# Silu experts: route and dispatch tokens in two halves, seven places for loaded rows

## The edit

- The routing is done for tiles 0 to 3 and then for tiles 4 to 7: logits, choice of experts, counts and slot numbers. Each half has its own PSUM bank.
- VectorE routes the first half after the low parts of the first half of the normalised input, and then does the low parts of the second half and its routing.
- GpSimd sends all six rounds of the first half (24 indirect DMAs), then all six rounds of the second half (24 more). The load of the rows of expert n still waits for all eight DMAs of round n.
- TensorE makes the counts of the first half before the shared expert's first projection and those of the second half after it.
- The ring of loaded rows has seven places and not six. One semaphore is folded into another, which shifts its counts.

```diff
-    WRING, XRING, YRING = 4, 6, 6
+    WRING, XRING, YRING = 4, 7, 6
...
+                def logits(h):
+                    norm.wait(pe, "full_done", DC * (h + 1))
+                    for i in tiles_of(h):
+                        for c in range(DC):
+                            last = nc.tensor.matmul(ps[:, h, i % HALF * EXP1:(i % HALF + 1) * EXP1], norm.full[:, c, i * P:(i + 1) * P],
+                                                    router[:, c, :], start=c == 0, stop=c == DC - 1)
+                    last.then_inc(ranked, 1)
+
+                def ranks(h):
+                    pe.wait_ge(routed, choice(h))
+                    for i in tiles_of(h):
+                        for j in range(i + 1):
+                            last = nc.tensor.matmul(ps[:, h, i % HALF * EXP1:(i % HALF + 1) * EXP1],
+                                                    before_b[:, :] if j == i else ones_b[:, :],
+                                                    chosen[:, j, PAD:], start=j == 0, stop=j == i)
+                    last.then_inc(ranked, 1)
+
+                for h in range(NB):
+                    logits(h)
+                ranks(0)
                 pe.wait_ge(net.shared1_split, 2)
                 for k, rows in enumerate(SHARED_TILES):
...
                     else:
-                        pe.wait_ge(routed, 1)
-                        for i in range(TT):
-                            for j in range(i + 1):
-                                last = nc.tensor.matmul(ps[:, 1, i * EXP1:(i + 1) * EXP1], before_b[:, :] if j == i else ones_b[:, :],
-                                                        chosen[:, j, PAD:], start=j == 0, stop=j == i)
-                        last.then_inc(ranked, 1)
+                        ranks(1)
+                        norm.wait_parts(pe)
                         project(4, k, rows, SU)
...
-                def dispatch(k):
-                    for i in range(TT):
+                def dispatch(h, k):
+                    for i in tiles_of(h):
                         nc.gpsimd.indirect_dma_start(out=net.slots, out_offset=bass.IndirectOffsetOnAxis(ap=slot_of[:, i, k:k + 1], axis=0),
...
-                pool.wait_ge(routed, 2)
                 pool.wait_ge(net.slots_empty, 16 * (EXP1 // 8) + 16 * (KV - 1))
-                for k in range(TOP1):
-                    dispatch(k)
+                for h in range(NB):
+                    pool.wait_ge(routed, places(h))
+                    for k in range(TOP1):
+                        dispatch(h, k)
...
+                def route(h):
+                    part, tiles = slice(h * HALF, (h + 1) * HALF), tiles_of(h)
+                    shown = ps[:, h, 0:HALF * EXP1].rearrange("p (i e) -> p i e", e=EXP1)
+                    dve.wait_ge(ranked, logits_full(h))
+                    link(nc.vector.tensor_copy(logit[:, part, 0:EXP1], shown))
+                    for i in tiles:
+                        last = nc.vector.max(best[:, i, :], logit[:, i, 0:EXP1])
+                    link(last)
...
+                    dve.wait_ge(routed, choice(h))
+                    link(nc.vector.tensor_tensor(below[:, 0, part, PAD:], chosen[:, part, PAD - 1:-1], chosen[:, part, PAD - 2:-2], ALU.add))
+                    for n in range(1, 5):
+                        old, back = below[:, (n - 1) % 2, part, :], 1 << n
+                        link(nc.vector.tensor_tensor(below[:, n % 2, part, PAD:], old[:, :, PAD:], old[:, :, PAD - back:-back], ALU.add))
...
+                    nc.vector.scalar_tensor_tensor(slot_of[:, part, :], found_at[:, part, :], -1.0, miss[:, part, :], ALU.add, ALU.add)\
+                        .then_inc(routed, 1)
+
+                norm.center(dve, 0, 0, TT)
+                norm.lows(dve, 0)
                 dve.wait_ge(consts, 70)
...
+                route(0)
+                norm.lows(dve, 1)
+                route(1)
```

More of the change, by code:

```diff
@@ L1713, in silu_experts_phase @@
         consts = sem("consts")
-        s_down_done = sem("s_down_done")
         y_added, x_stored = sem("y_added"), sem("x_stored")
         scores, routed, ranked = sem("scores"), sem("routed"), sem("ranked")
-        LOGITS, SHIFTED, EXPED = 1, 2, 3
+        SHIFTED, EXPED = NB, NB + 1
+        HALF = TT // NB
         chain = sem("chain")
@@ L1735, in s_up, with s_down_full @@
             return 2 * k + 2
+        def s_down_full(j):
+            return 2 * SH1 + j + 1
         def rest(n):
@@ L1743, in rest_full, with logits_full, ranks_full, choice @@
         def rest_full(n):
-            return 2 * SH1 + 3 * n + 1
+            return s_down_full(TT // 2 - 1) + 3 * n + 1
         def gate_full(n):
-            return 2 * SH1 + 3 * n + 2
+            return s_down_full(TT // 2 - 1) + 3 * n + 2
         def up_full(n):
-            return 2 * SH1 + 3 * n + 3
+            return s_down_full(TT // 2 - 1) + 3 * n + 3
         def of_act(n):
             return SH1 + n + 1
+        def logits_full(h):
+            return h + 1
+        def ranks_full(h):
+            return NB + h + 1
+        def choice(h):
+            return 2 * h + 1
+        def places(h):
+            return 2 * h + 2
+        def tiles_of(h):
+            return range(h * HALF, (h + 1) * HALF)
         def adds(n):
@@ L1826, in project @@
                         cols = slice(b * BANK, (b + 1) * BANK)
+                        if k == 0 and base == SG:
+                            norm.wait(pe, "parts_done", DC * (b + 1))
                         for c in range(DC):
@@ L1868, in _ @@
                     if i % 2:
-                        last.then_inc(s_down_done, 1)
+                        last.then_inc(full, 1)
                 def turn(n):
@@ L1875, in turn @@
                     else:
-                        pe.wait_ge(routed, 3)
+                        pe.wait_ge(routed, places(NB - 1) + 1)
                     for b in range(SLOTS):
@@ L2061, in s_low @@
                                             ALU.subtract).then_inc(act_split, 1)
-                norm.vector(dve)
-                dve.wait_ge(consts, 70)
[L2065 to L2096, removed]
+                line = below[:, 0, :, PAD:]
+                def route(h):
[6 more added lines that the diff above has]
+                    link(last)
+                    link(nc.vector.tensor_copy(take[:, part, 0:TOP1], best[:, part, 0:TOP1]))
+                    for i in tiles:
+                        last = nc.vector.match_replace(found[:, i, :], take[:, i, :], logit[:, i, :], TAKEN)
+                    link(last)
+                    nc.vector.tensor_scalar(chosen[:, part, PAD:], found[:, part, 0:EXP1], TAKEN, None, ALU.is_equal).then_inc(routed, 1)
+                    nc.vector.tensor_tensor(score[:, part, :], logit[:, part, 0:EXP1],
+                                            best[:, part, 0:1].broadcast_to([P, HALF, EXP1]), ALU.subtract).then_inc(scores, 1)
+                    dve.wait_ge(routed, choice(h))
[3 more added lines that the diff above has]
+                        link(nc.vector.tensor_tensor(below[:, n % 2, part, PAD:], old[:, :, PAD:], old[:, :, PAD - back:-back], ALU.add))
+                    nc.vector.scalar_tensor_tensor(row[:, part, D:].bitcast(I32), line[:, part, :], float(T),
+                                                   token[:, part].unsqueeze(2).broadcast_to([P, HALF, EXP1]), ALU.mult, ALU.add)
+                    dve.wait_ge(ranked, ranks_full(h))
+                    nc.vector.tensor_tensor(place[:, part, :], shown, region[:, :].unsqueeze(1).broadcast_to([P, HALF, EXP1]), ALU.add)
+                    link(nc.vector.scalar_tensor_tensor(valid[:, part, :], shown, float(CAPACITY), chosen[:, part, PAD:],
+                                                        ALU.is_lt, ALU.mult))
+                    link(nc.vector.tensor_tensor(place[:, part, :], place[:, part, :], valid[:, part, :], ALU.mult))
+                    for i in tiles:
+                        last = nc.vector.max(found_at[:, i, :], place[:, i, :])
+                    link(last)
+                    link(nc.vector.tensor_scalar(miss[:, part, :], found_at[:, part, :], 0.0, float(NOWHERE), ALU.is_equal, ALU.mult))
+                    nc.vector.scalar_tensor_tensor(slot_of[:, part, :], found_at[:, part, :], -1.0, miss[:, part, :], ALU.add, ALU.add)\
+                        .then_inc(routed, 1)
@@ L2122, in _ @@
                 for j in range(TT // 2):
-                    dve.wait_ge(s_down_done, j + 1)
+                    dve.wait_ge(full, s_down_full(j))
                     add_to_x(nc, net, 2 * j, ps[:, Y_BANKS[j]:Y_BANKS[j] + 1, :]).then_inc(y_added, 1)
```

## The program it belongs to

```python
TOP_K, CAP_FACTOR = 6, 2                      # T = 1024, D = 256, F = 176, E = 32
scores = softmax(x2d @ wg_router.T)
topk_w, topk_idx = top_k(scores, TOP_K)
topk_w = topk_w / (sum(topk_w) + 1e-20)
flat_idx = topk_idx.reshape(-1)
pos = cumsum(one_hot(flat_idx, E), axis=0) - 1
pos_in_e = take_along_axis(pos, flat_idx[:, None], axis=1)[:, 0]
C = CAP_FACTOR * (T * TOP_K // E)             # 384 places for each expert
valid = pos_in_e < C
xe = zeros((E, C, D)).at[flat_idx, safe_pos].add(x2d[tok_id] * vmask)
g = einsum('ecd,edf->ecf', xe, w_gate)
u = einsum('ecd,edf->ecf', xe, w_up)
ye = einsum('ecf,efd->ecd', silu(g) * u, w_down)
y = sum((ye[flat_idx, safe_pos] * vmask).reshape(T, TOP_K, D) * topk_w[..., None], axis=1)
sh = silu(x2d @ ws_gate) * (x2d @ ws_up) @ ws_down
return y + sh
```

## Baseline

| what | value |
|---|---|
| time, median of 3 | 1171.15 us (1167.15 to 1172.68) |
| profiled execution, its own time | 1174.6 us |
| its span | 1172.3 us |
| TensorE (PE) busy | 1062.2 us, 91% |
| VectorE (DVE) busy | 754.1 us, 64% |
| ScalarE (ACT) busy | 599.5 us, 51% |
| GpSimd (POOL) busy | 560.8 us, 48% |
| mean granted TensorE clock | 0.959 |
| indirect DMAs of the dispatch (page, costliest groups) | 48, 49.6 us busy, mean 1034 ns, 23.9 us idle before them |
| load of one expert's rows (page, DMA issues) | 432 KB, 4.7 us from issue to landing |

### Profiler output for the unedited kernel

How to read it: one execution, slowest core, us unless ns; L and a number is a source line. 1 busy time by engine, 2 the same in 40 slices (tenths; PEclk the granted TensorE clock), 3 DMA queues, 4 the chain that set the end, 5 groups by cost and what they waited for, 6 DMA issues and landing times. The chain is left out here.

```text
span 1172.3 us, 18189 instructions
## 1 busy us (share of the span) xinstructions
PE 1062.2 (91%) x6276; PEld 895.8 (76%) x6276; DVE 754.1 (64%) x1297; ACT 599.5 (51%) x1027; POOL 560.8 (48%) x408
## 2 busy tenths in 40 slices
PE   5899999999999999999998899988889239999992
PEld 4788888888888888888886766546657239999992
DVE  4777755777657775577755644655877027777777
ACT  3566643666536665466642433425333017777772
POOL 1664632746227562366412467732335744544442
PEclk9999999999999999999999999998998669999997
DMA  7400330005403970000002256612002525666666
GB/s 193 48 28 1 60 31 3 28 1 53 38 2 108 221 175 1 1 1 1 1 1 74 95 175 210 207 54 95 10 5 71 196 85 196 212 226 218 213 210 203
DMA packets 48714, 109.94 MB, mean 94 GB/s; under 512 B 8519, under 2 KB 29653, under 8 KB 46960
## 3 DMA queue, kind: packets, MB, share of 16 engines
q1 hardware_dynamic: 41712, 95.46, 30.0%
q0 software_dynamic: 6912, 13.30, 3.0%
HBM read 94.27 MB, written 41.29 MB: 116 GB/s over the span
## 5 line engine op out<-in xcount | busy, mean ns | idle before, releaser
L421 POOL TENSOR_TENSOR at_prob<-at_prob,at_inv_sum 128x1024 f32<-128x1024 f32 x128 | 243.8, 1907 | 287.9 <-DVE at_inv_sum L646 287.9
L611 ACT ACTIVATE at_pt_h<-ps 128x512 fp32r<-128x512 f32 x256 | 139.2, 596 | 147.9 <-PE ps L536 147.7
L696 DVE TENSOR_TENSOR at_pt_l<-ps,at_pt_h 128x512 fp32r<-128x512 f32 x256 | 164.5, 684 | 60.7 <-ACT at_pt_h L611 60.6
L685 DVE TENSOR_REDUCE at_neg_max<-ps 128x1 f32<-128x1024 f32 x128 | 156.1, 1219 | 39.7 <-PE ps L40 39.4
L578 ACT ACTIVATE at_prob<-ps,at_neg_max 128x1024 f32<-128x1024 f32 x128 | 143.8, 1123 | 18.2 <-DVE at_neg_max L685 18.2
L2029 POOL DMA_INDIRECT lines<-f_y,f_x_raw x96 | 96.4, 1004 | 106.5 <-ACT f_y L1954 84.0
L536 PE MATMUL ps<-ident,at_prob 128*128 128x128 f32 x1024 | 133.2, 273 | 3.8 <-POOL at_prob L421 3.8
L536 PEld LDWEIGHTS ps<-ident,at_prob 128*128 128x128 f32 x1024 | 119.3, 140 | 20.9 <-POOL at_prob L421 4.7
L38 PE MATMUL ps<-at_k_h,at_q_h 128*128 128x512 f32 x256 | 108.9, 425 | 0.0
L38 PE MATMUL ps<-f_x_h,f_e_h 128*128 128x384 f32 (+1 forms) x192 | 69.2, 360 | 39.8 <-issue 32.9
L40 PE MATMUL ps<-at_k_h,at_q_l 128*128 128x512 f32 x256 | 100.7, 393 | 0.0
(11 more groups left out here) (308 smaller groups left out, 2570.1 us busy)
## 6 DMA issues: line engine op xcount, KB each, us to landing
e_raw<-in_we SPq DMA_DIRECT2D x32, 624.0 KB
f_cw_row<-cw SPq DMA_DIRECT2D x32, 512.0 KB, 4.4
slots<-in_empty SPq DMA_DIRECT2D x4, 3456.0 KB, 42.6
f_x_raw<-slots SPq DMA_DIRECT2D x32, 432.0 KB, 4.7
lines<-in_empty SPq DMA_DIRECT2D x3, 2048.0 KB, 32.6
f_e_raw<-in_we SPq DMA_DIRECT2D x32, 128.0 KB, 2.9
at_wq_raw<-in_wq SPq DMA_DIRECT2D x4, 512.0 KB, 3.4
at_wo_raw<-in_wo SPq DMA_DIRECT2D x4, 512.0 KB, 3.2
```

The costliest lines, as they stand in the source:

```text
L421: nc.gpsimd.tensor_tensor(prob[:, t % RING, :], prob[:, t % RING, :], inv_sum[:, t:t + 1].broadcast_to([P, T]), ALU.mult).then_inc(normed, 1)
L611: nc.scalar.activation(pt_h[:, e[1] % PT, :], turned(e[1]), ACT.Copy).then_inc(pt_high, 1)
L685: nc.vector.tensor_reduce(neg_max[:, t:t + 1], slot(n, start), AX.XY, ALU.max, negate=True).then_inc(maxed, 1)
L696: nc.vector.tensor_tensor(pt_l[:, e[1] % PT, :], turned(e[1]), pt_h[:, e[1] % PT, :].bitcast(F32), ALU.subtract).then_inc(pt_split, 1)
```

## Expected

The prediction took GpSimd's dispatch to bound the kernel where the change acts. An earlier dispatch gave 5.7 us at least, a few more if ScalarE's first wait shortens; it took 8, forecasting 1163 us, range 1150 to 1173.

## Measured

The edit cost 1.4% of the run time.

The changed kernel takes 1186.74 us (median of 8 runs, 1183.93 to 1190.84), the kernel before 1170.73 us beside it (median of 8, 1165.0 to 1173.08). The ratio is 1.0144, with a 95% interval of 1.0121 to 1.0167: about 16 us slower. 1163 us with a range up to 1173 had been forecast.

A forecast was written before the change was run, and what follows sets the result against it.

The forecast's parts named there:

- The prediction's bound: Last layer, before the experts: GpSimd's issue of 48 indirect DMAs, 890.9 to 954.9 us, was taken to bound the kernel.
- ScalarE's unexplained waits: First expert: ScalarE reads rows turned by 916.3 us only at 947.2, the first product at 958.4; read as lasting while dispatch runs.
- the gain of at least 5.7 us: From the first expert to the kernel's end: all moves ahead with the dispatch's end, 5.7 us at least; 8 taken.
- The start of the dispatch: Routing of the first half on VectorE: dispatch starts at 885.2 us and ends at 949.2, 5.7 us earlier.
- Round 0 after 28 DMAs: First expert's rows: complete at 922.5 us, loaded about 929, 14 us later than turned before, still 18 before ScalarE took them.
- The way to slower that was named: First expert: ScalarE's wait follows the turned rows, runs from 929 us, experts start 13 us later, 1184 us; slower overall 0.13.
- ScalarE's 31 us: First expert: ScalarE's wait between TensorE's turned rows (916.3 us) and its reading them (947.2), taken to last while dispatch runs.
- The seventh place: Ring of loaded rows: one more place was claimed to save next to nothing.

## Afterwards

### Why the prediction was wrong

**The cause.** While GpSimd issues the 48 indirect DMAs of the dispatch one right behind the other, TensorE's semaphore updates, the signals by which ScalarE and VectorE learn that a product is there, come late for most of that stretch, by up to 34 us. The change moved the dispatch ahead onto the shared expert and so put more of TensorE's handovers into it. With the dispatch held back until both halves were routed, and all else of the change kept, the ratio to the kernel before was 1.0007 (0.9989 to 1.0025) in place of 1.0144 (1.0121 to 1.0167), each measured beside the kernel before. The early start of the dispatch is what costs 16 us.

- **The prediction's bound was right in part.** It said that the dispatch bounds the kernel there, and that ScalarE's unexplained waits until 947.2 and 958.4 us last while the dispatch runs. Without a dispatch the ScalarE instruction of the first wait started 0.03 us after TensorE had turned (transposed) the loaded rows, and the whole took 1128.64 us. But it isn't the end of the dispatch as such that bounds: with a pause after each four DMAs it ended 24 us later than in the changed kernel, and the second expert started 10.8 us earlier than before the change.
- **The step that failed: the gain of at least 5.7 us, by which the experts were to follow the dispatch.** It took these waits as a fixed state that ends with the dispatch, whatever is under way, and moved the first expert ahead by as much as the dispatch. The overlap of the shared expert with the dispatch was put at no cost. It did not ask which engine's signals were late and what else would then hang on them. Before, the last two updates of the shared expert, that of the first turned rows and those of the first expert fell into it, the projections were over at 901 us, and only the experts had to wait. In the changed kernel GpSimd starts at 881.5 us, and the second and third tile of the shared expert are still to come. Their updates came 9.8, 14.1, 33.7 and 31 us late, one behind the other, since TensorE starts a tile's gate projection only when ScalarE has read the one before, and its up projection only when VectorE has (901.06 and 912.61 us for the third tile, whose projections start at 901.11 and 912.66). VectorE took the third tile at 949.16 us instead of 901.82. Then the shared expert's last product (952.8 to 964.3 us) and the first transposes, which before ran under the dispatch, had to run after it: the second expert started 29.0 us after the end of the last DMA's issue, and 7.3 before the change. Of these 21.7 us more, the earlier dispatch gave back 5.4, so that the second expert started 105.1 us after the layer's first transposes and not 88.8, 16.3 us later (13.9 at the third expert, as before the change the second ran at a lower granted clock).
- **The start of the dispatch.** 5.7 us earlier had been estimated, 3.8 us were measured at its start and 5.3 at its end, counted from the layer's first transposes. A copy of 24 elements per partition took 2.38 us in the first half and 0.21 in the second, 2.2 us more, where the start falls short of the estimate by 1.9; why this copy is slow isn't known. This term was not what failed.
- **Round 0 after 28 DMAs.** The prediction let the rows of the first expert come later, as they are complete only after 28 DMAs, and put no cost on it. That held: with the dispatch started late and still sent by halves, TensorE got its first rows at 934.3 us instead of 915.5, and the time was that of before.
- **The way to slower that was named** (ScalarE's 31 us belong to the turned rows, and then follow them, 1184 us) came near the measured 1186.74 us by luck, for another reason. In the changed kernel ScalarE read the turned rows with no such wait, 0.04 us after TensorE's end at 964.94 us, when the dispatch was over. The time was near and the mechanism wasn't the one at work.
- **The seventh place.** It was sized as next to nothing, and together with the halves and the order it changed the time by 0.1% when the dispatch started as late as before. By itself it wasn't run.

Perfetto Trace Analysis, a page of the Trainium skill, says in the section on the tensor engine's instruction that the reported end of a matmul is computed and not observed, and that its semaphore update is pushed only once PSUM has acknowledged the bytes. The trace agrees that the end of a PE row isn't yet the time at which others may go on: 0.015 us lie between the two in quiet stretches, and 33.7 us in one case beside the dispatch. Whether the matmul's own end, the acknowledgement or the way of the update is held up isn't seen in these traces.

**What stays open.** Sending 128 bytes of each row and not 1152 left the updates as late (1184.96 us), and waiting for the landing of each four DMAs freed those of the shared expert (1165.77 us); each is one run, beside 1177.91 us of the kernel before. So it is the unbroken issue or the count of DMAs in flight, not the bytes; these two were not told apart. Nor is it explained why the lateness began about 22 us after the first DMA in the kernel before and 3 us after it in the changed one: a running dispatch alone isn't enough, since the kernel before had five updates on time beside it. The indirect DMAs that took 1.7 to 2 us in place of 0.97, at 892, 898 and 904 us of the kernel before, might be small pauses of the same kind and stand in just that time, but this was only read from the rows. Each of the three overlaps with VectorE's writing of the low parts of a shared-expert tile (from 892.20, 898.31 and 904.15 us). The changed kernel has two as well (1.42 us at 894.53, 1.66 at 914.14), and its updates stayed late behind them, so they can't be the whole of it.

### What to carry to other kernels

Before work is moved ahead in time, list what runs beside it at its new place and which engine signals to which there; here a burst of indirect DMAs, which already held the experts up beside the end of a TensorE stage, cost 16 us more beside a stage with TensorE in a loop of handovers. A wait that the profile puts down to "remote" or "issue" right behind a TensorE row is to be explained first: compare the end of the matmul, the semaphore's update and the start of the reader. Breaking a long burst of indirect DMAs by waiting for the landing of every few is worth a try even if the burst ends later for it; here one run with it took 12.1 us less than the kernel before.

### What the runs showed of the hardware

- TensorE's semaphore updates came 0.015 us after the modelled end of the matmul in quiet stretches, and 1.9 to 33.7 us after it in the changed kernel beside 48 indirect DMAs issued every 1.28 us. In the kernel before, those of the first 18 us of the same burst were on time and the later ones 3.5 to 31 us late. Updates of VectorE and ScalarE in the same stretch were on time (the reader started within 0.03 us).
- With rows of 128 bytes in place of 1152 the updates were as late (39.2 us at most, against 33.7).
- With pauses of 2.2 us after every four DMAs the recorded updates of the shared expert were on time (one execution). In the experts' loop of the kernel before and of the changed one, where GpSimd issues three indirect DMAs every 5.95 us, updates come within 0.07 us.
